# Class-centre smoothing and a 1x1 convolution: VectorE's order within a block, and loads ahead of stores

## What was changed

Five edits. (1) The sync engine issues a step's load before the store. (2) On VectorE, x_lo of block i (image_rests) is computed in step i, after the maximum of block i+1 and ahead of its search, not at the start of step i+1. (3) The differences for the blend move from between maximum and search to ahead of y_lo (rests), and the blend moves ahead of the mask. So VectorE's order in a steady step becomes blend, mask, differences, y_lo, maximum, x_lo, search. (4) For the first block of an image the differences and the squares are done one step later, in the step of its blend. (5) ScalarE's first two groups of steps of an image are unrolled, not one, and its wait for a store is made in the loop of the first images too.

```diff
--- before.py
+++ after.py
@@ -257,12 +257,17 @@
 
         def pairs(b, j, u):
 
-            return tail(b, j, u) and live(b, j, u, BLEND) and not entry(b, j, u)
+
+            return live(b, j, u, BLEND) and (tail(b, j, u) and not entry(b, j, u) or first_of(b, j, u, 2))
+
+        def first_of(b, j, u, n):
+
+            return live(b, j, u, 0) and isinstance(j, int) and j == 0 and u == n
 
         def alpha_done(b, j, u, half):
 
             n = nth(b, j, u) - BLEND
-            return 2 * n - (TOTAL - DELTA) + half + 1 if pairs(b, j, u) else done(n)
+            return 2 * n - (TOTAL - DELTA) + half + 1 if tail(b, j, u) and pairs(b, j, u) else done(n)
 
         def before(b, j, u):
 
@@ -298,12 +303,6 @@
 
             def step(b, j, u):
                 i = nth(b, j, u)
-
-                if live(b, j, u, 0) and live(b, j, u, STORE + 2):
-                    if isinstance(j, int) and j * U + u < U + 2:
-                        store(b - 2, GROUPS - 2 + (j * U + u + 2) // U, (u + 2) % U)
-                    else:
-                        store(b - 1, j - 2 + (u + 2) // U, (u + 2) % U)
                 if live(b, j, u, 0):
 
                     lag = U if first_image(b) else 2
@@ -317,6 +316,12 @@
                     sp.dma_start(w_in, fc_w.rearrange("(k p) c h w -> p k (c h w)", p=P)).then_inc(s_in, 16)
                     sp.dma_start(bias[:, :], fc_b.rearrange("(k p) -> p k", p=P),
                                  allow_slow_non_contiguous=True).then_inc(s_in, 16)
+
+                if live(b, j, u, 0) and live(b, j, u, STORE + 2):
+                    if isinstance(j, int) and j * U + u < U + 2:
+                        store(b - 2, GROUPS - 2 + (j * U + u + 2) // U, (u + 2) % U)
+                    else:
+                        store(b - 1, j - 2 + (u + 2) // U, (u + 2) % U)
                 if tail(b, j, u) and isinstance(j, int) and j == 0:
                     if u == 0:
                         store(b - 2, GROUPS - 1 - 1, U - 2)
@@ -412,7 +417,7 @@
                 n = nth(b, j, u) - lag
                 slot = (u - lag) % U
                 act.wait_ge(s_delta, done(n))
-                halves = 2 if lag == BLEND else 1
+                halves = 2 if tail(b, j, u) else 1
                 for half in range(halves):
                     part = slice(half * T // halves, (half + 1) * T // halves)
                     for t in range(part.start, part.stop):
@@ -437,7 +442,7 @@
                 if live(b, j, u, STORE):
                     n = i - STORE
 
-                    if behind(b, j, u, STORE + 2):
+                    if behind(b, j, u, STORE + 2) or not isinstance(j, int):
                         act.wait_ge(s_store[u % 2], landed((b * GROUPS + j) * 2 + u // 2 - STORE // 2 - 1))
                     for o in range(OC):
                         act.wait_ge(s_conv, done(n, OC) - OC + o + 1)
@@ -480,10 +485,10 @@
                     nc.scalar.activation(x_hi[:, :, 0:C], xt_of(b, j, u), ACT.Copy).then_inc(s_hi, 1)
                     if not taken(b, j, u):
                         keep_index(b, j, u)
-                    if live(b, j, u, DELTA):
+                    if live(b, j, u, DELTA) and not first_of(b, j, u, 1):
                         weigh(b, j, u, DELTA)
 
-            schedule(act, step)
+            schedule(act, step, apart=2)
 
         @block.vector
         def _(dve):
@@ -532,6 +537,13 @@
                 dve.wait_ge(s_pick, picked(j, u))
                 nc.vector.tensor_tensor(blend[:, slot, T - 1], pick_ps[u % 2], place[:, T - 1], ALU.subtract).then_inc(s_delta, 1)
 
+            def image_rests(n, tile):
+
+                dve.wait_ge(s_hi, done(n + 1))
+                if not isinstance(n, int) or n >= 1:
+                    dve.wait_ge(s_sum, done(n - 1))
+                nc.vector.tensor_tensor(x_lo[:, :, :], tile, x_hi[:, :, 0:C].bitcast(FP32), ALU.subtract).then_inc(s_lo, 1)
+
             def rests(b, j, u):
 
                 n = nth(b, j, u) - CONV
@@ -556,6 +568,10 @@
                     last = nc.vector.max_index(found[:, t, :], top[:, t:t + 1].to_broadcast([P, 8]), tile[:, t, :])
                 last.then_inc(s_found, 1)
 
+            def late(b, j, u):
+
+                return pairs(b, j, u) or tail(b, j, u) and not entry(b, j, u)
+
             def counts(b, j, u):
 
                 dve.wait_ge(s_sum, done(nth(b, j, u) - 1))
@@ -565,25 +581,33 @@
 
             def step(b, j, u):
                 i = nth(b, j, u)
-                if live(b, j, u, 1):
-                    dve.wait_ge(s_hi, done(i))
-                    if behind(b, j, u, 2):
-                        dve.wait_ge(s_sum, done(i - 2))
-                    nc.vector.tensor_tensor(x_lo[:, :, :], xt_of(*before(b, j, u)), x_hi[:, :, 0:C].bitcast(FP32),
-                                            ALU.subtract).then_inc(s_lo, 1)
+                if live(b, j, u, 1) and not taken(b, j, u):
+                    image_rests(i - 1, xt_of(*before(b, j, u)))
                 if pairs(b, j, u):
                     if picks(b, j, u):
                         picked_differences(b, j, u)
                     else:
                         differences(b, j, u, BLEND, blend_place(b, j, u))
-                if live(b, j, u, CONV) and tail(b, j, u) and not entry(b, j, u):
+                if live(b, j, u, CONV) and late(b, j, u):
                     rests(b, j, u)
                 if closes(b, j, u) and not live(b, j, u, BLEND):
                     counts(b, j, u)
+                if live(b, j, u, 0) and not taken(b, j, u):
+                    maximum(i, sim_of(b, j, u), behind(b, j, u, 1))
+                    search(i, sim_of(b, j, u))
+                if live(b, j, u, BLEND):
+                    slot = (u + 2) % U
+                    dve.wait_ge(s_alpha, alpha_done(b, j, u, 0))
+                    place = kept(blend_place(b, j, u))
+                    for t in range(T):
+                        if t == T // 2 and tail(b, j, u) and pairs(b, j, u):
+                            dve.wait_ge(s_alpha, alpha_done(b, j, u, 1))
+                        if t == T // 2 and closes(b, j, u):
+                            counts(b, j, u)
+                        last = nc.vector.scalar_tensor_tensor(blend[:, slot, t], blend[:, slot, t], alpha[:, u % 2, t:t + 1],
+                                                              place[:, t], ALU.mult, ALU.add)
+                    last.then_inc(s_y, 1)
                 if live(b, j, u, 0):
-                    if not taken(b, j, u):
-                        maximum(i, sim_of(b, j, u), behind(b, j, u, 1))
-                        search(i, sim_of(b, j, u))
                     dve.wait_ge(s_found, done(i))
 
                     if behind(b, j, u, 2):
@@ -592,29 +616,14 @@
                 if opens(b, j, u):
                     dve.wait_ge(s_setup_act, 3)
                     then(nc.vector.tensor_tensor(w_lo[:, :, :], w_ps, w_hi[:, :, :].bitcast(FP32), ALU.subtract))
-                if live(b, j, u, BLEND):
-                    slot = (u + 2) % U
-                    dve.wait_ge(s_alpha, alpha_done(b, j, u, 0))
-                    place = kept(blend_place(b, j, u))
-                    for t in range(T):
-                        if t == T // 2 and pairs(b, j, u):
-                            dve.wait_ge(s_alpha, alpha_done(b, j, u, 1))
-                        if t == T // 2 and closes(b, j, u):
-                            counts(b, j, u)
-                        last = nc.vector.scalar_tensor_tensor(blend[:, slot, t], blend[:, slot, t], alpha[:, u % 2, t:t + 1],
-                                                              place[:, t], ALU.mult, ALU.add)
-                    last.then_inc(s_y, 1)
-                if live(b, j, u, CONV) and (live(b, j, u, 0) or entry(b, j, u)):
+                if live(b, j, u, 0) and live(b, j, u, DELTA) and not first_of(b, j, u, 1):
+                    differences(b, j, u, DELTA, delta_place(b, j, u))
+                if live(b, j, u, CONV) and not late(b, j, u):
                     rests(b, j, u)
-
-                late = isinstance(j, int) and j == 0 and u == 1
                 if takes(b, j, u):
                     maximum(i + 1, sim_ps, True)
-                    if late:
-                        search(i + 1, sim_ps)
-                if live(b, j, u, 0) and live(b, j, u, DELTA):
-                    differences(b, j, u, DELTA, delta_place(b, j, u))
-                if takes(b, j, u) and not late:
+                if takes(b, j, u):
+                    image_rests(i, xt_of(b, j, u))
                     search(i + 1, sim_ps)
                 if closes(b, j, u) and tail(b, j, u):
                     dve.wait_ge(s_part, 1)
```

## The computation

```
sim   = einsum('bchw,nc->bnhw', l2(features), l2(centroids))     # 80 classes
idx   = argmax(sim, axis=1);  mask = one_hot(idx, 80)
sum_x = einsum('bnhw,bchw->bnc', mask, features)
count = sum(mask, axis=(2, 3))[:, :, None]
cent  = sum_x / maximum(count, 1.0)
delta = einsum('bnhw,bnc->bchw', mask, cent) - features
alpha = exp(-mean(square(delta), axis=1, keepdims=True))
x     = features + alpha * delta
out   = relu(einsum('bchw,oc->bohw', x, fc_w[:, :, 0, 0]) + fc_b[None, :, None, None])
```

## The kernel as it stood

| what | value |
|---|---|
| time, median of 3 runs | 3947.82 us (3942.33 to 3950.36) |
| the profiled execution, its own time | 3944.09 us |
| its span in the trace | 3941.5 us, granted TensorE clock 0.989 of full |
| PE busy | 3795.6 us (96%) |
| DVE busy | 3527.9 us (90%) |
| ACT busy | 3153.3 us (80%) |
| POOL busy | 2285.9 us (58%) |
| DMA | 803.35 MB, 204 GB/s over the span |
| steady stretch, 1900 to 2000 us | PE 98.77, DVE 91.89, ACT 81.98 us of 100 |

### Its profile

The page is one execution under the profiler, slowest core; times in us unless marked ns, Lnnn a source line. Parts: engine busy times, 40 slices in busy tenths (PEclk is TensorE's granted clock), DMA queues, the critical chain, the costliest instruction groups (busy, mean ns, idle before and its releaser), DMA issues.

```text
span 3941.5 us, 95636 instructions
## 1 busy us (share of the span) xinstructions
PE 3795.6 (96%) x26742; PEld 3338.6 (85%) x26742; DVE 3527.9 (90%) x9299; ACT 3153.3 (80%) x8258; POOL 2285.9 (58%) x2539
## 2 busy tenths in 40 slices
PE   9899999999999999999999999999999999999988
PEld 9888888888888888888888888888888888888866
DVE  7798998989989899898998989989898899989987
ACT  5687887878878788787887878878787888878888
POOL 0465665556656566566656565566665666656654
PEclk9999999999999999999999999999999999999999
DMA  5566666666666666666666666666666666666654
GB/s 150 153 215 193 215 214 202 209 201 215 215 198 214 198 215 215 200 216 203 213 205 211 208 206 210 201 215 212 204 209 202 213 209 208 213 201 217 216 175 161
DMA packets 376736, 803.35 MB, mean 204 GB/s; under 512 B 49200, under 2 KB 49792, under 8 KB 376704
## 3 DMA queue, kind: packets, MB, share of 16 engines
q1 hardware_dynamic: 279168, 537.28, 42.8%
q0 software_dynamic: 97536, 265.68, 20.4%
HBM read 533.02 MB, written 269.75 MB: 204 GB/s over the span
## 4 chain that ended last, share of the span: by engine, by line
PE 63%; DMA 14%; ACT 7%; issue 5%; DVE 4%; SPq 1%; POOL 1%; ACTq 1%; DVEq 0%; POOLq 0%
PE conv_ps L775 15%; PE sim_bank L670 14%; DMA stage<-in_x_dram 10%; PE sum_bank L647 10%; PE xt_ps L743 9%; PE conv_ps L780 7%; PE yt_ps L716 7%; ACT square L419 4%; DVE blend L524 2%; ACT result L444 2%; DMA blend<-centre_table,rows 2%; DMA centre_table<-centre 1%; SPq L296 1%; POOL blend L389 1%; DVE x_lo L572 1%
## 5 line engine op out<-in xcount | busy, mean ns | idle before, releaser
L389 POOL DMA_INDIRECT blend<-centre_table,rows x1923 | 2032.9, 1057 | 618.5 <-issue 594.2
L670 PE MATMUL sim_bank<-class_t,stage 128*128 128x80 f32 x7792 | 1205.2, 257 | 0.5 <-DVE class_t L509 0.5
L670 PEld LDWEIGHTS sim_bank<-class_t,stage 128*128 128x128 f32 x7792 | 1189.7, 194 | 0.7 <-DVE class_t L509 0.7
L419 ACT ACTIVATE square<-blend 128x256 bf16<-128x256 f32 x2048 | 827.8, 405 | 450.0 <-DVE blend L524 449.8
L604 DVE SCALAR_TENSOR_TENSOR blend<-blend,alpha,image 128x256 f32<-128x256 f32 x2048 | 859.2, 480 | 22.7 <-ACT alpha L424 22.4
L775 PE MATMUL conv_ps<-y_hi,w_hi 128*128 128x512 f32 x2048 | 851.7, 416 | 11.4 <-ACT y_hi L458 11.4
L775 PE MATMUL conv_ps<-y_hi,w_lo 128*128 128x512 f32 x2048 | 808.7, 395 | 0.0
L647 PE MATMUL sum_bank<-x_hi,mask 128*80 128x258 f32 x2048 | 677.0, 334 | 55.8 <-DMA stage<-in_x_dram 44.9
L444 ACT ACTIVATE result<-conv_ps,bias 128x512 f32<-128x512 f32 x1024 | 644.7, 681 | 58.9 <-issue 41.8
L542 DVE TENSOR_TENSOR y_lo<-yt_ps,y_hi 128x512 fp32r<-128x512 f32 x1024 | 657.3, 684 | 32.6 <-ACT y_hi L458 31.8
L480 ACT ACTIVATE x_hi<-xt_ps 128x1024 fp32r<-128x1024 f32 x495 | 512.9, 1036 | 183.2 <-PE sum_bank L647 182.4
(11 more groups left out here) (81 smaller groups left out, 3930.1 us busy)
## 6 DMA issues: line engine op xcount, KB each, us to landing
out_dram<-result SPq DMA_DIRECT2D x512, 512.0 KB, 3.6
stage<-in_x_dram SPq DMA_DIRECT2D x496, 512.0 KB, 5.0
blend<-centre_table,rows POOLq DMA_INDIRECT x1923
blend<-in_x_dram SPq DMA_DIRECT2D x16, 512.0 KB, 3.7
blend<-centre_table,index POOLq DMA_INDIRECT x93
centre_table<-centre POOLq DMA_DIRECT2D x16, 80.0 KB, 4.0
blend<-in_L_conv_fc_w_dram SPq DMA_DIRECT2D x1, 256.0 KB, 4.3
blend<-in_L_conv_centroids_dram SPq DMA_DIRECT2D x1, 80.0 KB, 2.0
```

Source lines behind the costliest of these rows:

```text
L389: pool.indirect_dma_start(blend[:, u, t, :], None, table, bass.IndirectOffsetOnAxis(place[:, t:t + 1], 0)).then_inc(s_gather[u], 16)
L419: nc.scalar.activation(square[:, t], blend[:, slot, t], ACT.Square, accum_out=distance[:, slot % 2, t:t + 1]).then_inc(s_dist, 1)
L670: return nc.tensor.matmul(tile[:, t, :], place[:, k, t * P:(t + 1) * P], class_t[:, k, :], start=(k == 0), stop=(k == KC - 1))
```

## Expected

TensorE was taken to bound the kernel, busy 3795.6 of 3941.5 us; terms of 85, 70 and 10 us sum to 165 us, 3947.8 - 165 = 3783, stated as 3785 us, range 3725 to 3865 us.

## Timing with the edit

New time over old: 0.9592, so faster.

The changed kernel takes 3782.29 us (median of 4 runs, 3780.78 to 3789.66) against 3945.07 us before (4 runs; the first three had the median 3947.82), a ratio of 0.9592 with a 95% interval of 0.9571 to 0.9613: 4.1% or 163 us faster. Its profiled execution has a span of 3786.8 us.

A forecast was written before the change was run, and what follows sets the result against it.

The forecast's parts named there:

- x_lo: Steady-block image transposes: weight loads wait 0.24 us for x_lo; moved ahead of search, saves about 0.19 us over some 450 blocks, 85 us.
- Loads: Each load waits behind a store waiting for ScalarE; sums stand still 81.6 us and 44.9 us; loads about 1 us earlier, 70 us.
- A shorter block taking a little back: Within the loads term: loads go out about 1 us earlier, the shorter block takes a little of that back; 70 us.
- Image boundaries: Image starts: VectorE waits 58.5 us for first gathers; late differences pass this, squares and blend give most back; 10 us gain.
- The way to a slower kernel: VectorE's queue: x_lo waits about 0.45 us for x_hi, blend for alpha; VectorE limits at 7.35 us a block, about 4000 us; slower 0.06.

## Review

### Why the prediction was right, and where its terms were off

The main cause of the measured 163 us is that TensorE, the engine that sets the time, lost two waits that came from the order of other engines' queues. Moving x_lo ahead of the search and the loads ahead of the stores, and nothing else, gave a ratio of 0.9596; the whole change, measured twice beside the kernel before, gave 0.9592 and 0.9596.

What each part gave is read below from the steps inside the images, 24 or 25 of the 32 of each overlapped image (from 30 us after one class mean to 25 us before the next), where a step is the time from one group of image transposes to the next.

**x_lo (VectorE's remainder of a block beside ScalarE's x_hi; forecast 85 us: 0.19 us in some 450 steps).** Right in mechanism, too small. The transposes of a block waited 0.24 us on each step for x_lo, whose input had been ready for 1.5 us. With x_lo ahead of the search the step goes from 7.23 to 7.00 us; 0.227 us over 32 steps and 15 images is 109 us. Alone the move gave only 63 us, because the shorter steps ran into the loads.

**Loads (forecast 70 us).** Right in mechanism, some 8 us too large. Before, 86 of 360 inner steps were longer than 7.23 us, by 62 us in sum; with the loads ahead of the stores none of 373 was. The forecast was worked out from 81.6 us of waits of the weight loads "for issue" and 44.9 us of the matmuls "for the stage". They are the same stalls, seen once on the weight load and once on the matmul behind it. One stall of the kernel before, with the transposes that begin this step and the two beside it:

```profile
1736.86 0.85 PEld L743 LDWEIGHTS xt_ps<-ident,stage 128*128 128x128 f32 x8 [0.24 <-DVE x_lo L572]
...
1744.08 0.86 PEld L743 LDWEIGHTS xt_ps<-ident,stage 128*128 128x128 f32 x8 [0.24 <-DVE x_lo L572]
...
1745.53 0.15 PEld L647 LDWEIGHTS sum_bank<-x_hi,mask 128*80 128x80 f32 x1 [0.60 <-issue]
1745.54 0.34 PE L647 MATMUL sum_bank<-x_hi,mask 128*80 128x258 f32 x1 [0.37 <-DMA stage<-in_x_dram]
...
1751.88 0.86 PEld L743 LDWEIGHTS xt_ps<-ident,stage 128*128 128x128 f32 x8 [0.23 <-DVE x_lo L572]
```

The step without the stall takes 7.22 us, the one with it 7.80 us: 0.58 us more, which is the weight load's wait (0.60 us) and not the matmul's (0.37 us). So it is in all of them: in the inner steps the weight-load row has 62 us, the matmul row 43 us, and the steps are 62 us longer. For x_lo the matmul row shows nothing at all on a steady step (57.5 us at 16 places, all but one of them at an image's start), while the weight-load row shows the 0.24 us. The price is the weight-load row. The loads ahead alone saved 49 us (3889.68 us; 54 us over the 15 images of the profiled execution), since the boundaries between images took 8 us back.

**"A shorter block taking a little back."** The step of the forecast that failed, in both directions. With x_lo moved and the stores still first, the shorter step does not take back a little: 131 of 360 inner steps are long, by 104 us in sum instead of 62. With the loads first it takes nothing back: no load wait is left. The two parts are therefore not additive: 63 us and 49 us alone, 158 us together, some 46 us more than their sum, of which 42 us (104 - 62) are the load waits that x_lo alone runs into. A timeline shows the margin. Before, a load went out at 1913.83 and its data were wanted 6.1 us later (the transposes of 1919.11 ended at 1919.97); with x_lo alone one went out at 1913.31 and its data were wanted at 1918.43, 5.1 us later, and came late; in the changed kernel one went out at 1909.98 and its data were wanted at 1916.50, 6.5 us later. From issue to landing a load takes (min/median/max), before, with x_lo alone, and in the changed kernel:

```profile
DMA to landing us min/median/max: 3.5/5.0/7.1
```

```profile
DMA to landing us min/median/max: 3.7/4.8/7.2
```

```profile
DMA to landing us min/median/max: 3.6/4.2/6.3
```

With 6.5 us to spend and 6.3 us the longest, no load is late; with x_lo alone, 5.1 us meets a median of 4.8 us and a longest of 7.2 us.

**Image boundaries (forecast 10 us).** Wrong in sign: they cost a little more than before. Beyond 32 steady steps and the load stalls an image took 6.4 us before and 7.4 and 6.8 us in two traces of the changed kernel, 14 and 6 us more over 15 images. On the matmul row the kernel before waited 57.5 us for x_lo at 16 places; the changed kernel waits 45.5 us for x_lo and 20.8 us for the blend (7.3 us before). The squares and the blend of the late block come in one step, as was forecast, and give back not most but all of the passed wait. VectorE's wait at one boundary before, and then in the changed kernel:

```profile
2082.68 1.23 DVE L524 TENSOR_TENSOR blend<-blend,image 128x1024 f32<-128x1024 f32 x1 [3.91 <-DMA blend<-centre_table,rows]
```

```profile
1995.73 1.23 DVE L529 TENSOR_TENSOR blend<-blend,image 128x1024 f32<-128x1024 f32 x1 [2.39 <-DMA blend<-centre_table,rows]
...
1998.97 1.67 DVE L607 SCALAR_TENSOR_TENSOR blend<-blend,alpha,image 128x256 f32<-128x256 f32 x4 [0.82 <-ACT alpha L429]
...
2002.01 1.22 DVE L529 TENSOR_TENSOR blend<-blend,image 128x1024 f32<-128x1024 f32 x1 [0.96 <-DMA blend<-centre_table,rows]
```

One wait of 3.91 us has become three of 2.39, 0.82 and 0.96 us.

So the forecast of 3785 us met the measured 3782 us partly by chance: x_lo was 24 us too small, the loads some 8 us and the boundaries 16 to 24 us too large. Set against the trace, 109 + 62 less 14 or 6 is 157 or 165 us, and the 15 images became 155 and 163 us shorter.

**The way to a slower kernel (x_lo waits some 0.45 us for x_hi and VectorE becomes the limit).** The wait came, but shorter:

```profile
DVE x_lo L545 <- ACT x_hi L485: 96.2, 385, 1.8
```

That is 0.2 us a step, and VectorE only spent spare time on it: x_lo was ready 1.29 us before it was wanted. In a steady stretch (1850 to 1950 us) TensorE's matmul row is busy for 100.0 of 100 us and VectorE for 97.4 us, so little was left before this way would have opened.

**Left open.** The moves of the differences and of the blend were not run one by one, nor was the late first block with the old order; only that all of them together are worth nothing beside the two parts is shown (3777.18 and 3780.06 us, ratios 0.9596 and 0.9596). Nor was ScalarE's part (a store wait, and two groups of steps unrolled) run without the new order of the loads; that the load stalls are gone from every inner step says that the order did it.

### What to carry to other kernels

When a queue issues a load behind a store, the load inherits the store's wait; put the load first, above all if something else is about to shorten the step, since the step is also the load's time budget. On an engine that is nearly full, order its work by who waits for the result: here 1.2 us of x_lo had TensorE waiting, 0.9 us of search did not. Do not add the waits of PE and PEld: they can be one stall seen twice. Here the step grew by the weight load's wait (0.58 us for 0.60), while the matmul row showed 0.37 us of it, and none of the 0.24 us for x_lo; compare the length of a step with and without the stall before you price it.

### What the runs showed of the hardware

GpSimd's small copy of the gather rows (128 x 4 values) became nearly ten times as long with nothing changed in it: min/median/max 183/203/526 ns before, 185/1937/2082 ns in the changed kernel. In both the copy reads and writes the on-chip memory. Where it is short and where it is long:

```profile
2007.89 0.20 POOL L384 COPY rows<-index 128x4 uint32 x1 [1.42 <-PE yt_ps L716]
```

```profile
1909.39 1.96 POOL L389 COPY rows<-index 128x4 uint32 x1
...
1910.08 1.23 DVE L529 TENSOR_TENSOR blend<-blend,image 128x1024 f32<-128x1024 f32 x1
```

The long copy starts during VectorE's blend and ends at 1911.35, as the differences end (1911.31); in between VectorE ran blend, mask and differences, all with two inputs in the on-chip memory, and then y_lo, which takes one from TensorE's output memory. All 292 copies of the changed kernel that took over 1.9 us start in the blend and end in y_lo. With x_lo and loads alone, where the differences do not follow the mask, the copy's median is 202 ns. The Trainium skill ("SBUF — State Buffer", Who interferes with whom) says that a VectorE instruction with two inputs in that memory and a GpSimd instruction that reads it exclude one another, and that the loser waits in full; the end times agree. That the exclusion is the cause is inferred from these times. The trace adds that a copy can wait through the rest of a run of such instructions, and that not every overlap costs: the short copy above (2007.89 to 2008.09) overlaps the end of the mask and the start of the blend. It cost nothing here: GpSimd went from 58% to 74% busy and nobody on the path waited for it.

The granted clock of TensorE fell to half after the stand at most image boundaries, for 3.4 or 6.8 us. Three stretches of 5 us around one boundary of the changed kernel, and the transposes in it:

```profile
core 0: us, PE busy (x) PEld busy (x) DVE busy (x) ACT busy (x) POOL busy (x), PEclk, DMA share, GB/s
...
2000.00:2005.00 5.00, 1.33 (x10) 1.04 (x10) 4.04 (x10) 2.80 (x10) 4.22 (x5) 0.92 0.50 168
2005.00:2010.00 5.00, 5.00 (x27) 5.00 (x28) 4.94 (x13) 3.35 (x7) 4.09 (x4) 0.50 0.56 139
2010.00:2015.00 5.00, 5.00 (x30) 4.41 (x30) 3.47 (x13) 3.91 (x12) 3.92 (x6) 0.90 0.71 246
```

TensorE had stood for most of the first stretch (1.33 us busy of 5) when the clock went to 0.50 of full, 1.2 instead of 2.4 GHz; eight transposes then took 1.97 us (at 2004.82), where they take 1.04 us in a steady step. In the kernel with x_lo and loads alone two images in the middle had no such fall, though TensorE had stood about as long at them (3.7 and 4.1 us, elsewhere 3.3 to 4.4), and took 229.3 us each; those with 6.8 us at half clock took 231.7 to 232.5 us. So 6.8 us at half clock cost about 2.8 us there; what decides whether the clock falls is not shown. It is no cause of the gain: the trace of the kernel before has 91 us at half clock in all, the two of the changed kernel 106 and 91 us. It does colour the single parts, whose traces have 69 us (x_lo alone) and 57 us (loads alone): by the 2.8 us for 6.8 that is an estimated 9 and 14 us of their gains.
